# Convolution taps folded into shifted matmuls, and layer 3's experts on tokens sorted by expert

### What does this kernel compute?

```python
zxbcdt = u @ W_in.T
xBC = zxbcdt[..., D_INNER:D_INNER + CONV_DIM]
xp = jnp.pad(xBC, ((0, 0), (D_CONV - 1, 0), (0, 0)))
xc = conv_b + sum((xp[:, w:w + l, :] * conv_w[:, w] for w in range(D_CONV)))
xBC = jax.nn.silu(xc)
```

### What was edited?

Two things. (1) The four taps are multiplied into four copies of the projection's weights at the start of the layer, and each convolution becomes four matmuls over input columns shifted by 0 to 3, added in one bank. ScalarE then writes the sum and its tanh, and VectorE makes one product. (2) In layer 3 GpSimd scatters each token's row twice into a table in HBM that is sorted by expert (48 tiles of 128 rows); twelve units of four tiles go through the gate, up and down products of their own expert (the weights are picked by a register); the results are stored, gathered back by GpSimd, and combined on VectorE. The shared expert runs densely ahead of the units. The helpers for places, scatter, gather and combination are those that layer 1 uses, with 16 in place of 8 experts.

```diff
-SORTED = {1: (8, 2, [list(range(NT))]), 2: (8, 1, [list(range(0, TPB)), list(range(TPB, NT))])}
+SORTED = {1: (8, 2, [list(range(NT))]), 2: (8, 1, [list(range(0, TPB)), list(range(TPB, NT))]),
+          3: (16, 4, [list(range(NT))])}
...
+    load_cols(k, 0, ends["first"], k.w_all, k.w_in[0])
     weights_ready(k, sp, 0)
     for i in range(NBLK):
         sp.wait_ge(k.x_in[i], 16)
+    load_cols(k, ends["first"], ends[0], k.w_all[:, ends["first"]:ends[0]], k.taps_in)
...
-    m.pre = [a.f32(516) for _ in range(m.NCH)]
+    m.th = [a.f32(BLK) for _ in range(2)]
...
-        matmul(k, bank, m.xbc[:, ch * P:(ch + 1) * P], m.xT[m.rows, c0:c0 + BLK]).then_inc(*m.pe.up("in", nb, ch))
+        pe.wait_ge(*m.folded)
+        for s in range(4):
+            w = m.wc[:, (3 - s) * m.NCH * P + ch * P:(3 - s) * m.NCH * P + (ch + 1) * P]
+            cut = s if nb == 0 else 0
+            out, lo = (bank[:, 0:BLK - cut], c0 + s) if m.back else (bank[:, cut:BLK], c0 + cut - s)
+            mm = matmul(k, out, w, m.xT[m.rows, lo:lo + BLK - cut], start=(s == 0), stop=(s == 3))
+        mm.then_inc(*m.pe.up("in", nb, ch))
...
+        n, bank = nb * m.NCH + ch, k.banks.see((m.name, "in", nb, ch))
         act.wait_ge(*m.pe.at("in", nb, ch))
-        if nb == 0:
-            act.wait_ge(*m.dve.at("state", 0))
-        else:
+        if nb:
             act.wait_ge(*m.pe.at("out", nb * TB - 1))
-            act.wait_ge(*m.dve.at("conv", nb - 1, ch))
-        act.e.activation(m.pre[ch][:, m.data], k.banks.see((m.name, "in", nb, ch)), ACT.Copy).then_inc(*m.act.up("conv_in", nb, ch))
-        act.wait_ge(*m.act.at("conv_in", nb, ch))
-        act.e.activation(m.cv[ch], m.pre[ch][:, m.tap(0):m.tap(0) + BLK], ACT.Identity, bias=m.cb[:, ch:ch + 1],
-                         scale=m.cw[:, 4 * ch:4 * ch + 1]).then_inc(*m.act.up("tap0", nb, ch))
-        act.wait_ge(*m.dve.at("halo", nb, ch))
-        act.e.activation(m.pre[ch][:, m.data], m.cv[ch], ACT.Tanh).then_inc(*m.act.up("conv_tanh", nb, ch))
+        act.e.activation(m.cv[ch], bank, ACT.Identity, bias=m.cb[:, ch:ch + 1])
+        if n >= 2:
+            act.wait_ge(*m.dve.at("conv", (n - 2) // m.NCH, (n - 2) % m.NCH))
+        act.e.activation(m.th[n % 2], bank, ACT.Tanh, bias=m.cb[:, ch:ch + 1]).then_inc(*m.act.up("conv_in", nb, ch))
...
-        o = m.cv[ch]
-        dve.wait_ge(*m.act.at("tap0", nb, ch))
-        for j in (1, 2, 3):
-            dve.then(dve.e.scalar_tensor_tensor(o, m.pre[ch][:, m.tap(j):m.tap(j) + BLK], m.cw[:, 4 * ch + j:4 * ch + j + 1], o,
-                                                ALU.mult, ALU.add))
-        dve.e.tensor_copy(m.pre[ch][:, m.halo], m.pre[ch][:, m.edge]).then_inc(*m.dve.up("halo", nb, ch))
         late.append(ch)
 
     def conv_end(nb, ch):
         while len(late) > 1 or (late and ch == m.NCH - 1):
             c = late.pop(0)
-            dve.wait_ge(*m.act.at("conv_tanh", nb, c))
-            dve.e.scalar_tensor_tensor(m.cv[c], m.pre[c][:, m.data], 1.0, m.cv[c], ALU.add, ALU.mult).then_inc(*m.dve.up("conv", nb, c))
+            dve.wait_ge(*m.act.at("conv_in", nb, c))
+            dve.e.scalar_tensor_tensor(m.cv[c], m.th[(nb * m.NCH + c) % 2], 1.0, m.cv[c], ALU.add, ALU.mult).then_inc(*m.dve.up("conv", nb, c))
...
+def pe_narrow_units(k, m, n):
+
+    pe, V, U = k.pe, m.V, m.units[n]
+    offsets = {}
+    weights_of = lambda tile: slice(0, P) if k.counting else bass.ds(offsets[tile], P)
+
+    def turn_rows(j):
+        u = unit(m, n, j)
+        bank = k.banks.take(pe, (m.name, "xT", u), m.act, "xT", u)
+        for c, (slot, lo, hi) in enumerate(chunk_uses(m, n)):
+            if lo == j * V:
+                pe.wait_ge(m.loaded[slot], k.value((m.name, "loaded", n, c)))
+        for v, tile in enumerate(unit_tiles(m, j)):
+            mm = turn(k, bank[:, QUARTERS[v]], xs_slot(m, n, tile))
+        mm.then_inc(*m.pe.up("xs_turned", u))
+
+    def gate_up(j):
+        u = unit(m, n, j)
+        bank = k.banks.take(pe, (m.name, "gu", u), m.dve, "h", u)
+        pe.wait_ge(*m.act.at("xT", u))
+        for v, tile in enumerate(unit_tiles(m, j)):
+            mm = matmul(k, bank[:, QUARTERS[v]], m.xT[u % 2][:, QUARTERS[v]], m.w1[:, weights_of(tile)], start=(v == 0))
+        mm.then_inc(*m.pe.up("gu", u))
+
+    def turn_hidden(j):
+        u = unit(m, n, j)
+        bank = k.banks.take(pe, (m.name, "hT", u), m.act, "hT", u)
+        pe.wait_ge(*m.dve.at("h", u))
+        for v in range(V):
+            mm = turn(k, bank[0:64, QUARTERS[v]], m.h[u % 2][:, 64 * v:64 * v + 64])
+        mm.then_inc(*m.pe.up("h_turned", u))
+
+    def down(j):
+        u = unit(m, n, j)
+        bank = k.banks.take(pe, (m.name, "out", u), m.act, "out", u)
+        pe.wait_ge(*m.act.at("hT", u))
+        for v, tile in enumerate(unit_tiles(m, j)):
+            mm = matmul(k, bank[:, QUARTERS[v]], m.hT[u % 2][0:64, QUARTERS[v]], m.w3[0:64, weights_of(tile)], start=(v == 0))
+        mm.then_inc(*m.pe.up("down", u))
+
+    pe.wait_ge(*m.dve.at("owners", n))
+    for j in range(U + LATE):
+        if j >= 2:
+            down(j - 2)
+        if 1 <= j <= U:
+            turn_hidden(j - 1)
+        if j == 0:
+            turn_rows(0)
+        if j < U:
+            for tile in unit_tiles(m, j):
+                if not k.counting:
+                    offsets[tile] = pe.e.value_load(m.offset[0:1, tile:tile + 1], min_val=0, max_val=(m.E - 1) * P)
+            gate_up(j)
+        if j + 1 < U:
+            turn_rows(j + 1)
+        yield 1
+
+
+def act_narrow_units(k, m, n):
+    act, U = k.act, m.units[n]
+
+    def rows(j):
+        u = unit(m, n, j)
+        if u >= 2:
+            act.wait_ge(*m.pe.at("gu", u - 2))
+        act.wait_ge(*m.pe.at("xs_turned", u))
+        act.e.activation(m.xT[u % 2], k.banks.see((m.name, "xT", u)), ACT.Copy).then_inc(*m.act.up("xT", u))
+
+    for j in range(U + LATE):
+        if j >= 2:
+            u = unit(m, n, j - 2)
+            if u >= 3:
+                act.wait_ge(m.stored[u % 3], k.value((m.name, "stored", u - 3)))
+            act.wait_ge(*m.pe.at("down", u))
+            act.e.activation(m.out[u % 3], k.banks.see((m.name, "out", u)), ACT.Copy).then_inc(*m.act.up("out", u))
+        if 1 <= j <= U:
+            u = unit(m, n, j - 1)
+            if u >= 2:
+                act.wait_ge(*m.pe.at("down", u - 2))
+            act.wait_ge(*m.pe.at("h_turned", u))
+            act.e.activation(m.hT[u % 2][0:64, :], k.banks.see((m.name, "hT", u))[0:64, :], ACT.Copy).then_inc(*m.act.up("hT", u))
+        if j == 0:
+            rows(0)
+        if j < U:
+            u = unit(m, n, j)
+            if u >= 2:
+                act.wait_ge(*m.pe.at("h_turned", u - 2))
+            act.wait_ge(*m.pe.at("gu", u))
+            gate = split(k.banks.see((m.name, "gu", u)), 4)[:, :, 0:64]
+            act.e.activation(split(m.h[u % 2], 4), gate, ACT.Tanh, scale=0.5).then_inc(*m.act.up("tanh", u))
+        if j + 1 < U:
+            rows(j + 1)
+        yield 1
+
+
+def dve_narrow_units(k, m, n):
+    dve, U = k.dve, m.units[n]
+    for j in range(U + LATE):
+        if j < U:
+            u = unit(m, n, j)
+            h, bank = split(m.h[u % 2], 4), split(k.banks.see((m.name, "gu", u)), 4)
+            dve.wait_ge(*m.act.at("tanh", u))
+            dve.then(dve.e.scalar_tensor_tensor(h, h, 1.0, bank[:, :, 0:64], ALU.add, ALU.mult))
+            dve.e.scalar_tensor_tensor(h, bank[:, :, 64:128], 0.5, h, ALU.mult, ALU.mult).then_inc(*m.dve.up("h", u))
...
-    for t in range(NT):
-        last = dve.step(dve.e.tensor_tensor(k.xn[:, t, :], k.xn[:, t, :], weight(k, "m3_opb"), ALU.add))
-    dve.after(last)
...
-    if m.d:
-        dve.wait_ge(*forward.dve.at("mixed"))
+    dve.wait_ge(*(forward.dve.at("mixed") if m.d else ffn.dve.at("with_bias")))
...
+def ffn3_plan(k):
+
     a = k.arena
-    E = 16
-    R = Shared()
-    R.lg, R.gates = (a.f32(NT * E).rearrange("p (t e) -> p t e", e=E) for _ in range(2))
-    R.route = route_room(k, E)
-    R.gT, R.hid, R.sg = ([a.f32(BLK) for _ in range(n)] for n in (2, 3, 2))
-    return R
-
-
-F3_CHUNKS = 9
-
-
-def pe_ffn3(k, m, R):
-    pe, E, NC = k.pe, 16, F3_CHUNKS
-    bank = k.banks.take(pe, (m.name, "lg"), m.dve, "lg")
+    m = sorted_plan(k, "ffn", 3, 16, P, 4, NT)
+    w = dense_plan(k, "dense", 3, 1, m.out[0:2], None, tanh=True)
+    w.w1, w.w2, w.w3 = weight(k, "f3_sgate"), weight(k, "f3_sup"), weight(k, "f3_sdown")
+    m.shared = w
+    m.h, m.hT = [a.f32(256) for _ in range(2)], [a.f32(512) for _ in range(2)]
+    m.w1, m.w3 = weight(k, "f3_gu"), weight(k, "f3_dn")
+    m.idx_e, m.source = weight(k, "idx16"), lambda t: k.xn[:, t, :]
+    rows = k.xnT.rearrange("p (j d) -> p j d", d=P)
+    m.xs_in_xnT, m.chunk, m.xs = True, [4], [rows[:, 0:8, :]]
+    m.back = [[[rows[:, 8 + 2 * i + s, :] for s in range(2)] for i in range(4)]]
+    return m
...
+FFN3_WAIT = 8
+GATHER3_STEPS = 3
+
+
+def pe_ffn3(k, m):
+    pe, E = k.pe, m.E
+    bank = k.banks.take(pe, (m.name, "lg", 0), m.dve, "lg", 0)
```

(193 more changed lines are left out.)

61 lines of the change are left out of this document (30 added, 31 removed).

### Where does the old version spend its time?

One profiled execution on the slowest core, in us unless ns is written; L12 is line 12 of the kernel. 1 busy time (PEld: TensorE's weight loads), 2 busy tenths in 40 slices (PEclk: granted clock), 3 DMA queues, 4 the chain that ended last, 5 costly groups with the idle time before them and its releaser, 6 DMA issues.

```text
span 1955.5 us, 24780 instructions
## 1 busy us (share of the span) xinstructions
PE 1374.2 (70%) x8846; PEld 882.7 (45%) x8846; DVE 1092.8 (56%) x3052; ACT 720.2 (37%) x1632; POOL 332.9 (17%) x440
## 2 busy tenths in 40 slices
PE   4388548598663577778778888963972665796795
PEld 4165446487663333433343444422541333463363
DVE  4755665334555667766555466631325656666677
ACT  2355423343111234454523444560431123343342
POOL 0032252411453100000021000023003000230132
PEclk9689777799886678798968899985995756897698
DMA  9000000210013000000100000001100000000000
GB/s 308 0 1 1 1 1 19 62 47 20 22 28 137 7 1 1 1 1 1 44 14 20 20 13 13 9 22 33 33 23 18 1 0 1 1 1 0 1 1 22
DMA packets 44567, 46.44 MB, mean 24 GB/s; under 512 B 3744, under 2 KB 40864, under 8 KB 43168
## 3 DMA queue, kind: packets, MB, share of 16 engines
q1 hardware_dynamic: 38240, 35.41, 5.5%
q0 software_dynamic: 4096, 8.40, 1.5%
q10 hardware_dynamic: 2112, 1.05, 0.2%
HBM read 28.32 MB, written 16.52 MB: 23 GB/s over the span
## 4 chain that ended last, share of the span: by engine, by line
PE 37%; DVE 21%; ACT 8%; issue 3%; POOL 2%; DMA 0%; POOLq 0%; ACTq 0%; DVEq 0%
PE banks L327 31%; PE banks L331 4%; DVE weights L2371 3%; DVE arena L940 3%; ACT arena L2449 2%; DVE arena L2055 1%; PE banks L2294 1%; ACT arena L852 1%; POOL sorted L1615 1%; ACT arena L1984 1%; POOL xn L1632 1%; ACT weights L2301 1%; DVE arena L1836 1%; DVE arena L1839 1%; DVE arena L949 1%
## 5 line engine op out<-in xcount | busy, mean ns | idle before, releaser
L327 PE MATMUL banks<-arena 128*128 128x128 f32 (+5 forms) x3274 | 434.3, 331 | 66.9 <-POOL arena L1388 25.7
L327 PEld LDWEIGHTS banks<-arena 128*128 128x128 f32 (+3 forms) x3274 | 322.8, 189 | 152.2 <-issue 97.7
L327 PE MATMUL banks<-weights 128*128 128x128 f32 (+12 forms) x1418 | 269.8, 345 | 20.2 <-DVE weights L2371 5.8
L327 PE MATMUL banks<-arena,weights 128*32 128x512 f32 (+11 forms) x1204 | 177.1, 506 | 99.4 <-DVE arena L919 50.1
L331 PE MATMUL banks<-weights,arena 128*128 128x128 f32 (+1 forms) x688 | 132.0, 303 | 125.0 <-DVE arena L949 73.3
L327 PE MATMUL banks<-weights,arena 128*128 128x128 f32 (+4 forms) x1200 | 195.1, 316 | 20.1 <-ACT arena L883 8.5
L327 PEld LDWEIGHTS banks<-weights 128*128 128x128 f32 (+5 forms) x1418 | 131.2, 151 | 169.4 <-issue 123.6
L2371 DVE TENSOR_REDUCE weights<-banks 128x1 f32<-128x512 f32 (+5 forms) x344 | 184.0, 596 | 33.5 <-PE banks L327 33.2
L2449 ACT ACTIVATE arena<-banks 128x512 f32<-128x512 f32 x288 | 153.6, 605 | 87.8 <-PE banks L327 87.1
L327 PEld LDWEIGHTS banks<-weights,arena 128*128 128x128 f32 (+2 forms) x1200 | 148.2, 182 | 77.5 <-issue 38.6
L331 PEld LDWEIGHTS banks<-weights,arena 128*128 128x128 f32 (+1 forms) x688 | 86.6, 154 | 160.5 <-issue 103.2
(11 more groups left out here) (372 smaller groups left out, 1833.6 us busy)
## 6 DMA issues: line engine op xcount, KB each, us to landing
arena<-w_in SPq DMA_DIRECT2D x2, 2048.0 KB, 9.5
sorted<-s SPq DMA_DIRECT2D x2, 1472.0 KB, 21.1
results<-arena SPq DMA_DIRECT2D x46, 64.0 KB, 1.5
sorted<-s SPq DMA_DIRECT2D x1, 2560.0 KB, 25.4
arena<-sorted SPq DMA_DIRECT2D x5, 512.0 KB, 4.3
results<-arena SPq DMA_DIRECT2D x20, 128.0 KB, 1.8
xnT<-sorted SPq DMA_DIRECT2D x10, 256.0 KB, 3.0
weights<-w_in SPq DMA_DIRECT2D x1, 2148.5 KB, 13.2
```

The costliest lines, as they stand in the source:

```text
L327: return k.pe.e.matmul(out, lhsT, rhs, start=start, stop=stop, skip_group_check=True)
```

### How long did it take before?

| | before |
|---|---|
| median of 3 runs | 1948.1 us (1947.52 to 1950.66) |
| profiled execution, its own time | 1956.95 us |
| its span in the profile | 1955.5 us |
| TensorE matmul busy | 1374.2 us (70%) |
| TensorE weight load busy | 882.7 us (45%) |
| VectorE busy | 1092.8 us (56%) |
| ScalarE busy | 720.2 us (37%) |
| GpSimd busy | 332.9 us (17%) |
| mean granted clock of TensorE | 0.81 |

### What happened to the run time?

Run time went down by 1.0%.

The kernel after takes 1929.1 us (median of 4 runs, 1926.2 to 1930.9) against 1947.8 us: 0.990 of the time before, 95% interval 0.988 to 0.992. That is faster, but by 19 us where 72 were forecast, and outside the range of 1820 to 1922 us. It is also less than 2%, from which on a change is counted as faster here, so by that mark it is "same", to which the forecast gave 0.02. The profiled execution took 1927.58 us, its span 1926.3 us at a mean granted clock of 0.81.

What follows compares the result with a forecast made beforehand. Convolution stretches were taken as limited by handoffs, with TensorE busy 49.72 of 50 us ahead of the second. 1948 - 24 (convolutions) - 65 (experts) + 17 (scatters, gathers, folding) = 1876 us, range 1820 to 1922.

Steps and rivals of the forecast that it cites:

- a net 96 us of work: Layer 3 experts: TensorE loses 168 us of chunk products and gets back 72 us for units and shared expert.
- 65 us of it on the path: Layer 3 experts: the part of TensorE's net 96 us counted as time gained, since part falls where handoffs limit.
- 24 us gained by 40 convolutions: Layers 0 and 3: each convolution's four matmuls take 0.6 us less than the chain they replace, 24 us in all.
- 2 us for folding: Charge of 2 us for folding the taps into the weights.
- four matmuls (3.5 us): Each convolution, layers 0 and 3: four 512-column matmuls at 0.88 us, scaled to clock 1.00, an estimated 3.5 us.
- a chain of 4.1 us: Each old convolution: three VectorE taps in series, 2.3 us, and the wait for ScalarE before them, 1.8 us.
- The rival of the prediction: Strongest way to the other side: slow convolutions and exposed scatter and gather against 96 us from experts, 1972 us; slower 0.06.
- The first part: Half of the 40 convolutions run at half clock, 7.0 us of matmuls for a chain of 4.1 us: +58 us.
- Of the second: Layer 3: scatter and gather are exposed in full, +62 us.
- 15 us for both: Layer 3, GpSimd: 15 us charged for 32 scatters (31 us) before its mixer work and as many gathers near the end.

### Why was the prediction right in the taps and wrong in the experts?

**The main cause.** The change is worth 19 us instead of 72 because the sorted experts gave nothing. In each of their units (four tiles of sorted rows) TensorE waited for the load of its rows, since SyncE issued that load, which takes 3.0 us, behind the store of a result that had only just been computed. With the loads issued one unit earlier, and nothing else changed, the kernel took 1885.8 us instead of 1929.1. That would have lain in the forecast range (1820 to 1922, with 1876 as the forecast). A second cause is the gathers on GpSimd, with 24 us.

**The step that failed.** The prediction had TensorE lose a net 96 us of work by sorting and put 65 us of it on the path. It counted the work of the engines, the scatters and the gathers, but never the loads that feed the units, nor the order in which one queue issues loads and stores. The stretch of layer 3 in which the units run grew from 82 to 107 us, and TensorE's busy share there fell from 97% to 76%. The code held the answer: with one unit to a load, the load of unit c + 1 stands behind the store of unit c - 2, whose result is ready only in the step that also wants the rows of unit c + 1.

The 96 us of work was too large as well. With sorting alone TensorE's matmul time fell by 31 us (1374.2 to 1343.5), with the loads in time by 67 us (to 1307.1), each at the clock of its own run. And the way from the start of layer 3 to the stretch of its first convolutions, to which the forecast gave no time of its own, grew from 67.3 to 74.6 us in the whole change and to 79.9 us with sorting alone, with the sums for the places in its chain of waits.

The wait cost more than its length. The nine loads in the chain of waits are 28 us, and TensorE stood idle 20 us for them; 43 came back. TensorE's granted clock in the stretch of the units and in the one behind it was 0.83 and 0.88 with the pauses, and 0.98 and 1.00 without, and its matmul time in the two fell by 17 and 6 us. The Trainium skill (DMA: Bandwidth & Descriptors, Anatomy of one DMA) gives about 2.0 us of fixed cost and 436 GB/s for a transfer issued by GpSimd, by which a load of 256 KB would be an estimated 2.6 us; these were issued by SyncE, for which that figure is not given, and the trace has 3.0 us. The same page of the Trainium skill (Rules for kernel authors) says to issue a DMA early and wait late, and the 43 us bear it out.

**The taps: right in the mechanism, near in size partly by luck.** The forecast was 24 us gained by 40 convolutions less 2 us for folding. The kernel before with the taps alone changed took 1932.2 us against 1950.9, 19 us less; between the two profiled executions it is 26 us, 13 in layer 0 and 14 in layer 3, with 1 us back in between. It came about otherwise than was counted. The sum set four matmuls (3.5 us) against a chain of 4.1 us that left out the one matmul that was there before; like for like, with three more, its own rows give 1.5 us a convolution, some 58 us in all. And the price of 3.5 us held at full clock only: in layer 3's first convolutions of the kernel after, at a granted clock of 0.55, they took 7.4 us each (46.5 us of matmul for 50 instructions, eight to a convolution), and in the second ones, at clock 1.00, 3.1 us (18.3 us for 48). The two errors go against each other. Even so layer 3 gained 14 us with the taps alone.

**The rival of the prediction.** Taps at half the clock and scatter and gather exposed in full were to bring 1972 us. The first part did occur, in one stretch, and layer 3 still gained 14 us by the taps. Of the second, the scatters were not seen on the path: GpSimd finished them at 1567.5 us and its next instruction came 34.9 us later, when ScalarE had its input ready. The gathers were exposed in part: with plain copies by SyncE in their place the kernel took 1904.8 us, 24 us less, of the some 36 us for which they occupy GpSimd. The prediction had charged 15 us for both; that term was too small by about 9 us. The reason is that the gathers share GpSimd with five steps of the mixer for each tile, and both are needed at that time: a tile took 4.6 us, of which 2.3 were two gathers.

**Together.** With the loads issued one unit earlier and plain copies by SyncE in place of the gathers, which leaves the rows in the wrong order, the kernel took 1861.7 us. That is 67 us below the change as it stands, the sum of what the two edits gave alone. The experts' gain is there. With real gathers and loads in time it is 46 us on top of the taps (1932.2 to 1885.8), where the forecast had 65 less 15 for scatter and gather; it was hidden by the wait for the loads. How much a better interleaving of real gathers would recover was not tried. Sorting alone, with the convolutions as before, took 1966.7 us against 1950.9; with the loads one unit earlier 1928.0 us against 1955.4. So sorting with its loads in time gives about 27 us by itself and about 46 us on top of the taps. That less of it hides behind the mixers once VectorE's taps are gone is a guess that no run tested. The kernel with sorting alone was slower than before and not level with it: in the profiles its layer 3 is 11.5 us longer, and the way to its first convolutions by itself 12.6 us longer; its layer 0 ended 6 us later, for which no cause was found.

### What carries over to other kernels?

When work becomes a stream of small units fed by DMA, price the feed as well as the engines: write down for each queue the order of its waits and ask whether a load stands behind a store whose data are made in the step that needs the load. Ask too what else the engine that issues indirect transfers has to do at that time, since much of its issue time is then paid (here 24 of 36 us). A short pause that recurs can also lower TensorE's clock (here 2.3 us in every 10.2, and 0.83 instead of 0.98), so taking it away can give back more than the pause.

And compare like with like: where a chain leaves out an instruction that is there before, the new chain must leave it out too.

### What did the runs show of the hardware that was not expected?

From 1575 to 1650 us of the kernel after the granted clock was 0.50 to 0.64 in each 25 us, although TensorE was busy for 22 to 24 of them, with pauses of 0.8 to 2.3 us; then it rose to 1.00. TensorE had been idle for 5.7 us before the stretch of the first convolutions began at 1558.6 us. Looked at in steps of 5 us the clock was 0.50 from 1555 to 1590 us, 0.80 and 0.89 in the next two, and 0.50 again from 1600 to 1645 us. In that time TensorE ran for 21 us (from 1573.5 us) and for 20 us (from 1601.1 us) without a pause. Two lines of this stretch, and one of the second half:

```profile
1575.00:1600.00 25.00, 22.01 (x65) 12.45 (x64) 7.80 (x41) 5.75 (x17) 0.00 (x0) 0.64 0.00 1
1600.00:1625.00 25.00, 22.15 (x44) 10.72 (x45) 7.82 (x35) 5.19 (x13) 0.79 (x2) 0.50 0.00 0
...
1800.00:1825.00 25.00, 25.00 (x100) 13.80 (x98) 8.65 (x23) 10.50 (x23) 3.18 (x8) 1.00 0.04 11
```

Such matmuls over 64 rows ran at 1.00 in the second half (last line), so their form alone does not explain it. The Trainium skill (TensorE: Matmul & The Clock Gate, What's actually happening) says that the low clock is the default and that activity releases it; by that rule the clock would have risen early in the first convolutions, and this trace does not agree. What would have raised it was not tried. At the price of the second stretch, 3.1 us instead of 7.4, the twelve convolutions of the first would need an estimated 50 us less of TensorE, an upper bound of what the low clock cost there.

Indirect transfers occupied GpSimd for 0.94 to 1.03 us in most cases, and 0.30 us passed between the two of a tile, in scatter and gather alike. With as many bytes copied plainly by SyncE, GpSimd was busy for 38.3 us of the last stretch instead of 66.7.
